# Paced weight loads, a last FFN in two passes, a third score slot and VectorE relus in a transformer layer

### Which function is being tuned?

```python
...
        qkv = encodings @ attn_w.T + attn_b
        qkv = qkv.reshape(b, n, HEADS, 3 * HEAD).transpose(0, 2, 1, 3)
        q, k, v = jnp.split(qkv, 3, axis=-1)
        mask = jnp.arange(n)[:, None] <= jnp.arange(n)[None, :]
        scores = jnp.einsum('bhki,bhqi->bhkq', k, q) / math.sqrt(HEAD)
        scores = jnp.where(mask, scores, NEG_INF)
        probs = jax.nn.softmax(scores, axis=2)
        combined = jnp.einsum('bhkq,bhkl->bhql', probs, v)
        out = combined.transpose(0, 2, 1, 3).reshape(b, n, HIDDEN)
        return out @ out_w.T + out_b
...
        s = jnp.einsum('btd,dm->btm', x, Win) + bin_
        h = jax.nn.relu(s[..., None] * W1 + b1)
        g = jnp.einsum('btmh,mh->btm', h, W2) + b2
        out = jnp.einsum('btm,md->btd', g, Wout) + bout
...
    x = x + _L0_attn_ref(_layernorm(x, axis=-1), ...)
    x = x + _L0_ffn_ref(_layernorm(x, axis=-1), ...)
```

### What was edited?

In stage 0 the weight loads are split and issued one piece after each round's masks, the first ones behind waits; the values of the second stage's tokens are projected before its queries and keys. The epilogue behind the last stage runs SC, relus, FC and WO twice, on 256 tokens each, and each layernorm pair is normalised at once. In group 3 stages `SLOTS` is 3: scores may use a third slot made of the banks `psF` 1 and 2, and chains use bank 0 alone, at most one ended chain (or one WO) a round. The relus of the FFN that falls into group 3 stages (that of the group 2 stage before) go to VectorE, as a multiply-add and a maximum with zero. Not shown: one semaphore for each head pair in place of two in turn for the copies of q and k, an exponential on one column at ScalarE's start, and waits that follow from the pieces.

```diff
...
@@ -60,12 +60,12 @@
         C[min(n, len(C) - 1)][5].extend(side)
 
     if i == 0:
-        for u in (1, 2, 3):
+        for u in (1, 2, 3, 4):
             for k in range(2):
                 chain("QK", 0, u, k)
         for t in range(4):
             chain("V", 0, t, 1)
-        for u in (4, 5, 6, 7):
+        for u in (5, 6, 7):
             for k in range(2):
                 chain("QK", 0, u, k)
         lead = len(C)
@@ -82,22 +82,32 @@
         for t in range(4):
             for r in range(2):
                 chain("OP", epi, t, r)
+    if i == 0:
+        for t in range(4):
+            chain("V", nx, t, 0)
     if has_n:
         for u in range(3):
             for k in range(2):
                 chain("QK", nx, u, k)
-    if has_n:
+    if has_n and has_e:
         for t in range(2):
             chain("V", nx, t, 0)
     sc = len(C)
-    if has_e:
+    if i == nst:
+        for g in range(2):
+            chain("SC", epi, g)
+            chain("FC", epi, g)
+            for t in (2 * g, 2 * g + 1):
+                for r in range(2):
+                    H.append(("WO", epi, t, r, len(C), []))
+    elif has_e:
         chain("SC", epi)
     if has_n:
-        for t in range(2, 4):
+        for t in range(2 if has_e else 4, 4):
             chain("V", nx, t, 0)
         for k in range(2):
             chain("QK", nx, 3, k)
-    if has_e:
+    if has_e and i < nst:
         chain("FC", epi)
         for t in range(4):
...
@@ -135,6 +145,15 @@
             for h in range(2):
                 after(max(lead - 1, 0) + 2 * t + h if has_n else 0, ("XB", epi, t, h))
             after(op0 + 2 * t + 1, ("LS", epi, 1, t))
+    if i == nst:
+        for t in (1, 3):
+            after(op0 + 2 * t + 1, ("LR", epi, 1, t // 2))
+            for q in (t - 1, t):
+                after(op0 + 2 * t + 1, ("LN", epi, 1, q), ("T2", epi, q, 0))
+        for g in range(2):
+            for j in range(8):
+                after(sc + 2 * g, ("RE", epi, j, g))
+    elif has_e:
         after(op0 + 5, ("LR", epi, 1, 0))
         after(op0 + 6, ("LN", epi, 1, 0), ("T2", epi, 0, 0), ("LN", epi, 1, 1), ("T2", epi, 1, 0))
         after(min(op0 + 9, sc - 1), ("LR", epi, 1, 1))
...
@@ -146,7 +165,7 @@
 
 PART = 2
 MM_US = 0.216
-SLOTS = (2, 2, 2, 2)
+SLOTS = (2, 2, 2, 3)
 EVEN = (1, 1, 0.5, 0.5)
 
...
@@ -310,7 +329,8 @@
         s_xln = [[sb(f"s_xln{i}{k}", [128, 1024], BF16) for k in range(2)] for i in range(2)]
         s_combn = [sb(f"s_combn{k}", [128, 512], BF16) for k in range(2)]
         s_g = sb("s_g", [65, 512], BF16)
-        s_s = s_xln[1][1][:, :].bitcast(F32)
+        s_s = [s_xln[1][1][:, :].bitcast(F32) for _ in range(nst - 1)] + [s_xln[0][1][:, :].bitcast(F32)]
+        s_aff = s_xln[1][0][:, :].bitcast(F32)
         s_ob = sb("s_ob", [128, 1024], BF16)
         s_tril = sb("s_tril", [128, 128], BF16)
         s_bqk = sb("s_bqk", [128, 16], F32)
...
@@ -353,6 +374,8 @@
                     slot_used[k], slot_exp[k] = 2 * pos + j, 2 * s.a + j + 1
             elif s.kind in PSF_KINDS:
                 key = s[:4]
+                if s.kind in ("OP", "SC", "FC", "WO") and s.i == nst - 1:
+                    third = False
                 if s.c0 == 0:
                     f = min([b for b in range(1 if third else 3) if b not in open_], key=lambda b: ended[b])
                     bank[key], nth[key] = f, used[f]
@@ -372,6 +395,10 @@
 
             return s.kind in ("QK", "V") and s.i % NG in (1, 2) and s.i > 0
 
+        def relu_on_vector(i):
+
+            return i % NG == 2
+
         def sem(name):
             return st.enter_context(nc.semaphore(name))
 
...
@@ -399,6 +426,18 @@
         ld_ow = [sem(f"ow{r}_in") for r in range(2)]
         ld_ffn, ld_row = sem("ffn_in"), sem("bias_rows_in")
         blk = st.enter_context(nc.Block())
+
+        def passes(i):
+
+            return 2 if i == nst - 1 else 1
+
+        def pass_tokens(i, g):
+            n = QB // passes(i)
+            return slice(g * n, (g + 1) * n)
+
+        def relus(i, g):
+
+            return 8 * (i + g + 1)
 
         def tok0(i):
             return divmod(i, NG)[0], divmod(i, NG)[1] * QB
...
@@ -572,22 +612,20 @@
                           lambda c: s_ow[:, b * 4096 + c * 512:b * 4096 + (c + 1) * 512])
                 elif s.kind == "SC":
                     for k in range(2):
-                        w.wait_ge(x2t_in[k], 32 * (i + 1))
+                        w.wait_ge(x2t_in[k], 32 * i + (32 if passes(i) == 1 else 16 * (a + 1)))
                     w.wait_ge(ld_ffn, 48)
-                    ct = s_ct[i % 2]
-                    chain(s, f, lambda c: s_win[:, c * 128:(c + 1) * 128],
-                          lambda c: ct[:, c * QB:(c + 1) * QB])
+                    ct = s_ct[i % 2][:, :].rearrange("p (c t) -> p c t", c=8)[:, :, pass_tokens(i, a)]
+                    chain(s, f, lambda c: s_win[:, c * 128:(c + 1) * 128], lambda c: ct[:, c, :])
                 elif s.kind == "FC":
-                    w.wait_ge(relud, 8 * (i + 1))
-                    ct = s_ct[i % 2]
-                    chain(s, f, lambda c: s_fmat[:, c * 64:(c + 1) * 64],
-                          lambda c: ct[:, c * QB:(c + 1) * QB], rows=64)
+                    w.wait_ge(relud, relus(i, a))
...
@@ -694,14 +732,25 @@
                         w.wait_ge(relud, 8 * i)
                     w.wait_ge(consts, 16 * 6)
                     psum_ready(w, key)
-                    e.tensor_scalar(s_s, psF[bank[key]], s_bin[:, 0:1], None,
+                    tk = pass_tokens(i, a)
+                    e.tensor_scalar(s_s[i][:, tk], psF[bank[key]][:, 0:tk.stop - tk.start], s_bin[:, 0:1], None,
                                     ALU.add).then_inc(free[bank[key]], 1)
+                elif s.kind == "RE" and relu_on_vector(i):
+                    tk = pass_tokens(i, b)
+                    out_of_psum(w, ("SC", i, b, 0))
+                    w.wait_ge(relud, 8 * i + a)
+                    e.tensor_scalar(s_aff[:, tk], s_s[i][:, tk], s_w1[:, a:a + 1], s_b1[:, a:a + 1],
+                                    ALU.mult, ALU.add).then_inc(scaled, 1)
+                    w.wait_ge(scaled, 8 * (i // NG) + a + 1)
+                    e.tensor_scalar(s_ct[i % 2][:, a * QB + tk.start:a * QB + tk.stop], s_aff[:, tk], 0.0, None,
+                                    ALU.max).then_inc(relud, 1)
                 elif s.kind == "FC":
-                    if i:
+                    if i and a == 0:
                         psum_ready(w, ("WO", i - 1, 3, 1))
                         psum_ready(w, ("WO", i - 1, 3, 0))
...
@@ -747,27 +799,44 @@
             def wqk(u):
                 e.dma_start(s_wqk[:, u * 2048:(u + 1) * 2048], wqk_h[u]).then_inc(ld_wqk[u], 16)
 
-            def wv(r):
...
+            def wv_part(r, k):
+                c = slice(r * 4096 + k * 2048, r * 4096 + (k + 1) * 2048)
+                e.dma_start(s_wv[:, c], wv_h[r][:, k * 2048:(k + 1) * 2048]).then_inc(ld_wv[r], 16)
...
+            def late_weights(h):
+
+                if h < 2:
+                    wqk(3 + h)
+                elif h < 4:
+                    wv_part(1, h - 2)
+                elif h < 7:
+                    wqk(h + 1)
+                elif h < 11:
+                    ow_part((h - 7) // 2, (h - 7) % 2)
+                elif h == 11:
+                    e.dma_start(bvb[:, 0:8], bv_h).then_inc(ld_row, 16)
+                    e.dma_start(obr[0:1, 0:1024], ob_h).then_inc(ld_row, 16)
+                    e.dma_start(s_win[:, :].rearrange("p (c f) -> p c f", c=8),
+                                win_h.rearrange("(c p) f -> p c f", c=8)).then_inc(ld_ffn, 16)
+                elif h == 12:
+                    e.dma_start(s_fmat[:, :].rearrange("p (c f) -> p c f", c=8),
+                                fmat_h.rearrange("(c p) f -> p c f", c=8)).then_inc(ld_ffn, 16)
+                    e.dma_start(s_wout[:, :], wout_h).then_inc(ld_ffn, 16)
+
+            w.wait_ge(ld_xr[2], 16)
             wqk(0)
-            wv(0)
             for k in range(2):
                 w.wait_ge(xt_in[k], 32)
-            for u in range(1, 4):
-                wqk(u)
-            wv(1)
-            for u in range(4, 8):
-                wqk(u)
-            for r in range(2):
-                e.dma_start(s_ow[:, r * 4096:(r + 1) * 4096], ow_h[r]).then_inc(ld_ow[r], 16)
-            e.dma_start(s_win[:, :].rearrange("p (c f) -> p c f", c=8),
-                        win_h.rearrange("(c p) f -> p c f", c=8)).then_inc(ld_ffn, 16)
-            e.dma_start(s_fmat[:, :].rearrange("p (c f) -> p c f", c=8),
-                        fmat_h.rearrange("(c p) f -> p c f", c=8)).then_inc(ld_ffn, 16)
-            e.dma_start(s_wout[:, :], wout_h).then_inc(ld_ffn, 16)
-            e.dma_start(bvb[:, 0:8], bv_h).then_inc(ld_row, 16)
-            e.dma_start(obr[0:1, 0:1024], ob_h).then_inc(ld_row, 16)
+            wv_part(0, 0)
+            wv_part(0, 1)
+            w.wait_ge(k_in[0], 64)
+            w.wait_ge(q_in[0], 32)
```

(68 more changed lines are left out.)

### What did one profiled run look like?

How to read it: one execution, slowest core, us unless ns; L and a number is a source line. 1 busy time by engine, 2 the same in 40 slices (tenths; PEclk the granted TensorE clock), 3 DMA queues, 4 the chain that set the end, 5 groups by cost and what they waited for, 6 DMA issues and landing times.

```text
span 1921.8 us, 45323 instructions; the slowest of 8 cores (1911.6 to 1921.8 us)
## 1 busy us (share of the span) xinstructions
PE 1662.2 (86%) x15492; PEld 844.1 (44%) x15762; DVE 788.8 (41%) x1638; ACT 1296.5 (67%) x1729; POOL 488.6 (25%) x661
## 2 busy tenths in 40 slices
PE   2369999999899999999899999999898999987854
PEld 1134445444444445445444445445444445444421
DVE  3143434343374434344264534354255524431224
ACT  0126687787846688778845688778855678787951
POOL 1112413122142413113132423113123322213101
PEclk9689999999999999999999999999999999999977
DMA  8744544243174836154064725343245734331123
GB/s 168 124 85 112 122 121 107 49 134 78 38 173 92 170 86 143 41 124 102 21 163 97 182 62 167 54 117 93 38 125 119 165 78 137 77 89 45 19 67 105
DMA packets 331757, 196.53 MB, mean 102 GB/s; under 512 B 288975, under 2 KB 305359, under 8 KB 331024
## 3 DMA queue, kind: packets, MB, share of 16 engines
q1 hardware_dynamic: 326656, 184.64, 40.7%
q0 software_dynamic: 4080, 8.92, 2.9%
q10 hardware_dynamic: 800, 0.05, 0.0%
HBM read 85.00 MB, written 33.55 MB: 62 GB/s over the span
## 4 chain that ended last, share of the span: by engine, by line
PE 62%; issue 12%; ACT 9%; DVE 8%; DMA 3%; SPq 3%; POOL 2%; another core or an unknown queue 0%; DVEq 0%; ACTq 0%; POOLq 0%
PE psS L492 25%; PE psS L524 13%; PE psF L492 12%; PE psO L548 11%; ACT s_probs L726 7%; DVE s_xln L677 3%; DMA s_xr<-x 2%; ACT s_ct L739 2%; DVE s_st L663 2%; DVE s_xr L691 1%; SPq L473 1%; DVE s_combn L652 1%; DMA s_xlnT<-s_xln 1%; POOL s_xr L789 1%; PE psS L587 1%
## 5 line engine op out<-in xcount | busy, mean ns | idle before, releaser
L726 ACT ACTIVATE s_probs<-psS 128x1024 bf16<-128x1024 f32 (+2 forms) x1280 | 1071.4, 894 | 460.4 <-PE psS L524 456.1
L783 POOL TENSOR_TENSOR s_probs<-s_probs,s_tril 128x256 bf16<-128x256 bf16 x512 | 334.6, 674 | 1293.8 <-ACT s_probs L726 1293.7
L548 PEld LDWEIGHTS psO<-s_v,s_probs 128*128 128x128 bf16 x8704 | 348.9, 98 | 210.4 <-issue 78.0
L548 PE MATMUL psO<-s_v,s_probs 128*128 128x65 bf16 x8704 | 372.6, 194 | 44.2 <-DVE s_combn L652 22.5
L524 PE MATMUL psS<-s_q,s_k 64*128 64x512 bf16 (+3 forms) x1280 | 375.7, 352 | 39.2 <-ACT s_probs L726 21.1
L524 PE MATMUL psS<-s_qx,s_k 64*128 64x512 bf16 (+3 forms) x1280 | 375.7, 352 | 30.1 <-ACT s_probs L726 29.1
L492 PE MATMUL psS<-s_xlnT,s_wqk 128*128 128x512 bf16 x1163 | 304.8, 383 | 10.7 <-issue 6.8
L492 PE MATMUL psF<-s_xlnT,s_wqk 128*128 128x512 bf16 x754 | 202.2, 389 | 51.8 <-DMA s_xlnT<-s_xln 45.7
L492 PE MATMUL psS<-s_wv,s_xlnT 128*128 128x512 bf16 x810 | 206.4, 381 | 6.9 <-issue 6.3
L647 DVE RECIPROCAL s_rc<-psO 128x4 f32<-128x4 f32 x256 | 45.6, 178 | 338.9 <-PE psO L548 337.6
L492 PEld LDWEIGHTS psS<-s_xlnT,s_wqk 128*128 128x128 bf16 x1248 | 107.8, 98 | 163.0 <-issue 61.5
(11 more groups left out here) (63 smaller groups left out, 962.7 us busy)
## 6 DMA issues: line engine op xcount, KB each, us to landing
s_xr<-x SPq DMA_DIRECT2D x66, 512.0 KB, 5.8
out<-s_xr SPq DMA_DIRECT2D x64, 512.0 KB, 3.5
s_xl<-x SPq DMA_DIRECT2D x62, 512.0 KB, 4.9
s_qx<-s_q SPq DMA_DIRECT2D x256, 64.0 KB, 2.0
s_k<-s_kst SPq DMA_DIRECT2D x512, 32.0 KB, 1.9
s_wqk<-wqk_p POOLq DMA_DIRECT2D x8, 512.0 KB, 18.1
s_wv<-wv_r POOLq DMA_DIRECT2D x2, 1024.0 KB, 19.9
s_ow<-ow_r POOLq DMA_DIRECT2D x2, 1024.0 KB, 39.4
```

The costliest lines, as they stand in the source:

```text
L548: mm = e.matmul(psO[:, t * 65:(t + 1) * 65], P[:, o:o + 128], s_v[:, (kt * NH + h) * 65:(kt * NH + h + 1) * 65], start=first and j == 0 an ...
L726: e.activation(s_probs[(a % 2) * 2 + j][:, c0:c1], psS[:, o + c0:o + c1], AF.Exp, bias=0.0, scale=0.125).then_inc(expd, 1)
L783: e.tensor_tensor(dg, dg, tri, ALU.mult).then_inc(masked, 1)
```

### What were the times without the change?

| what | value |
|---|---|
| time, median of 3 runs | 1924.74 us (1920.87 to 1927.96) |
| profiled execution: its own time | 1923.33 us |
| profiled execution: span of its slowest core | 1921.8 us |
| TensorE (PE) busy | 1662.2 us, 86% |
| ScalarE (ACT) busy | 1296.5 us, 67% |
| VectorE (DVE) busy | 788.8 us, 41% |
| GpSimd (POOL) busy | 488.6 us, 25% |
| one exponential, mean over its forms | 0.894 us |
| one relu on ScalarE, 128x512 | 0.815 us |
| one biased evacuation of a chain on VectorE, 128x512 | 0.750 us |
| granted TensorE clock, mean of the cores | 0.971 to 0.973 |

### Faster or slower?

The kernel now needs 1.0% less time.

The changed kernel takes 1903.11 us (median of all 20 executions) against 1927.13 us for the kernel before in as many. Without them the medians are 1903.0 and 1924.2 us, and the ratio is 0.9896, with a 95% interval of 0.9876 to 0.9916. The forecast was 1879 us, between 1856 and 1901: the direction was right, and the gain is some 20 us in place of 46.

The account below looks back on a forecast made before the run. The prediction took the kernel to be bound by TensorE, busy 86% of the span, wherever nothing stops it. Gains of 22 + 16 + 8 = 46 us were to turn 1924.7 into 1879 us, between 1856 and 1901.

Parts of the forecast that it names:

- The start: Stage 0: x lands some 8 us earlier, first attended head near 45 us, some 15 us of new waits; 22 us gained.
- Group 3: Group 3 stages: a third score slot removes most of 6.5 us of TensorE waits; 4 us net a stage, 16 over four.
- The way to a slower kernel: Group 3, one bank: some 42 chains and products each wait about 0.75 us, 126 us over four stages, about 2021 us; slower 0.02.
- The relus on VectorE: Group 3 stages: relus leave ScalarE; sixteen VectorE instructions stand ahead of evacuations and divisions, within the 4 us net a stage.
- The end: Last FFN: first pass hides behind the second's layernorm, about 6 us, plus 2 us for earlier output rows and stores; 8 us.

### Why was the prediction wrong?

The main cause of the measured outcome is the start: with the paced weights and the new order of stage 0 alone the kernel took 1899.2 us against 1919.8 before, 0.9908 of the time (0.9884 to 0.9933), with the whole change 0.9896 (0.9876 to 0.9916). The other parts cancel. The forecast summed 22 us at the start, 16 us in group 3 and 8 us at the end to 46; by stages it was 19 + 1.5 - 1.2.

- **The start, forecast 22 us: right in mechanism, and in size for stage 0.** Stage 0 went from 169.5 to 145.6 us. The masks no longer stand behind all weight issues (15.3 us of TensorE's waits gone), the first copies of k no longer land beside a crowd of weights (a wait of 17.1 us became 7.2), and the waits for transposed x fell from 45.7 to 35.7 us; waits for weights came in, 12.7 us. The steps on the way were less well sized: the first attended head came at 54 us where 45 was forecast, and the waits for weights and for the second stage's transposes were 22 us (12.7 and 9.5) where 15 was, while the copies of k were not in the sum. That the total fits is in part luck. Not foreseen either is that stage 1 pays back 4.9 us, which leaves 19: its next x is issued later in the stage (12.7 us after its start, 9.4 before), behind the copies of k, a head's division waits behind that x on VectorE, and the granted clock falls to 0.98 behind the wait. What each piece of the start earns was not run apart.
- **Group 3, forecast 4 us a stage, 16 us: the step that failed.** The step said that a third slot takes most of the 6.5 us of score waits away and that this is worth 4 us net, so that the price, one bank for the chains and VectorE's extra work, is small. The waits did go (to 0.8 us in one stage), but the three pairs of a group 3 stage and the group 0 stage behind it became 3.6 us longer together, and only the last stage got 5.1 us shorter. With the limits on the chains but without the slot, a pair rose from 220 to 230.7 us; with the slot (and the relus on ScalarE in both) it came back to 220. The slot's worth and its price are equal there. Part of the price is seen: 3.2 us of waits for the one bank in one stage, two chains of a stage moved behind its last round, and a granted clock of 0.98 in place of 1.00. How the rest divides between the one bank and the limit of one ended chain a round was not tried. In the last stage little feed work is left, the limits alone cost 1.2 us, and with them the slot still won 7.7 us (146.3 to 138.6, relus on ScalarE). The way to a slower kernel that the prediction named, a wait of 0.75 us for each of 42 chains, would have been 31.5 us a stage; the limits alone cost 10.8.
- **The relus on VectorE, counted as part of that gain: they cost 6.9 us.** The prediction said that sixteen VectorE instructions would stand ahead of evacuations and divisions, but gave them no price of their own. TensorE's wait for the division went from 2.4 to 5.8 us a stage, and in the last stage the second product waited 9.6 us for the relus, against 6.0 on ScalarE (means over the cores of the profiled executions). The 6.9 us are the sum over the three pairs and the last stage, from one profiled execution of each kernel; with two slots in every stage the same sum, against the start alone, is 5.2 us. With the relus back on ScalarE and the slot kept the kernel took 1891.6 and 1892.1 us, two executions beside 1919.8 us before on the same chip.
- **The end, forecast 8 us: measured 1.2 us the wrong way.** The step said that the first pass hides behind the second's layernorm. It did not: VectorE took the first pass's scores out of PSUM only after that layernorm, and on TensorE the second pass's scores stood behind the first pass's product, which waits for its relus. With one pass the epilogue took 0.4 us more; with the scores of both passes put first in the order it took 6.3 us less, 52.2 us. That is 6.7 us less than with one pass, so the size was near the forecast for another order. The third slot took 1.6 us from the same place, by its one bank.
- **The range, 1856 to 1901 us,** left no room for two of three terms to vanish together; the upper end missed the measured median by 2 us.

### What carries over to other kernels?

A wait that disappears from the profile is worth time only if nothing that was given for it (here PSUM banks and an even feed) is paid in the same stage: run the price alone, without the gain, and see what it costs. Splitting work into passes overlaps nothing by itself; every engine goes through its own list in order, and the second pass's first step has to stand ahead of whatever waits in the first. Before work is moved to a less busy engine, look at what stands behind it in that engine's order: 41% busy said nothing about the divisions that TensorE was waiting for.

### What did the runs show of the hardware?

TensorE's granted clock fell to its lower level (1.2 GHz of 2.4) in the middle of busy stages, behind short waits, which the kernel before does not show there: stage 3 has a granted clock of 0.98 after the change and 1.00 before. Timeline of TensorE in the kernel after, core 6:

```profile
...
475.31 0.65 PE L588 MATMUL psO<-s_v,s_probs 128*128 128x65 bf16 x16 [1.77 <-DVE s_combn L690]
...
477.87 1.09 PE L588 MATMUL psO<-s_v,s_probs 128*128 128x65 bf16 x16
...
```

The group that ended 1.77 us without work took 0.65 us, the next such group 1.09. The length of the wait does not decide it: in this same execution the clock fell behind that wait on three of the eight cores and not on the other five, and with two slots and the relus on VectorE it fell behind a wait of 1.8 us on two of eight. With one bank and two slots it fell in stage 3 on six of eight cores, though no wait of TensorE there was over 1.35 us. What tells the cores apart was not tried.

GpSimd, with the weight loads of the kernel before issued in a row, came to its next issue 16.66 and then 26.86 us later, with no reason shown, and its masks stood behind. With the same loads spread over the rounds no such gap stands in the trace of the kernel after, and the first mask comes at 49.17 us in place of 83.67. What GpSimd waited for stays open.
